# Residual add, slice weights and slice sums: two sweeps over the node tiles made into one

### What does this kernel compute?

```python
x2 = x + h                                        # h = relu(sums over edges + bias)
z  = layernorm(x2)                                # (x2 - mean) / sqrt(var + 1e-5), no gain, no offset
fx_mid = z @ W_fx + b_fx                          # 8 heads x 64
x_mid  = z @ W_x + b_x
sw = softmax((x_mid @ W_slice + b_slice) / clip(temperature, 0.1, 5.0))   # per node and head, over 64 slices
norm  = sw.sum(over nodes)
token = einsum('bhnc,bhng->bhgc', fx_mid, sw) / (norm[..., None] + 1e-5)
q, k, v = token @ W_q, token @ W_k, token @ W_v
o = softmax(q @ k.T * 64 ** -0.5) @ v             # per head, 64 slices
out = x2 + einsum('bhgc,bhng->bhnc', o, sw).reshape(N, 512) @ W_out + b_out
```

### Which lines change?

`join` and `slice_weights` become one stage, `slice_sums`. x2 is no longer normalised: the logits are computed from x2 itself with weights whose column mean is taken off (in setup, by a product with ones), and the row's 1/std is multiplied in when the bias is added on DVE. The slice sums use softmax weights scaled by 1/std, and each x2 tile carries two more columns, its mean and its standard deviation, so that the product also gives the weighted mean to take off and the plain sum of the weights. `swT` holds the scaled weights, and the output multiplies by std. Square roots and reciprocals are taken for 7 tiles at a time; the residual add runs 10 tiles ahead of the slice sums; all loops over tiles are written out. PSUM holds the four sums and one bank each for the turned h, the turned x2, the logits and the turned weights. The output loads x2 back tile by tile, and its matmuls read `swT` directly, without a copy on ACT. `acc` lives on into this stage, and setup's zeros share its memory.

```diff
+                v_at["wc"] = n[0]
...
+                dve.wait_ge(p_step, pe_at["centre"])
+                for k in range(2):
+                    link(V.scalar_tensor_tensor(out=c.wc[:, k, :], in0=pm[0][:], scalar=-1.0 / D, in1=c.wc[:, k, :],
+                                                op0=ALU.mult, op1=ALU.add))
...
+                pe.wait_ge(v_step, v_at["wc"])
+                for k in range(2):
+                    m = M(pm[0][:], ones[:], c.wc[:, k, :], start=k == 0, stop=k == 1)
+                done(m)
...
-def join(c):
-def slice_weights(c, x2, swT, p_sum, bank):
...
+GROUP = 7
+LEAD = 10
+XM = 2 * GROUP
+def slice_sums(c, swT, std, p_sum, bank):
...
+        p_h, p_xT, p_l, p_t = bank
...
+        def devs(g):
+            h = g % 2 * GROUP
+            return xm[:, h:h + GROUP, D + 1:D + 2].rearrange("p a n -> p (a n)")
+        STEPS = range(-LEAD, NT + 1)
...
+            @block.vector
+                def add(j):
+                    dve.wait_ge(x_in[j % 4], 16 * (j // 4 + 1))
+                    dve.wait_ge(h_turned, j + 1)
+                    if j >= XM:
+                        dve.wait_ge(x2_out[j % XM], 16 * (j // XM))
+                        dve.wait_ge(sum_done, j - XM + 1)
+                    V.tensor_tensor(xm[:, j % XM, 0:D], p_h[:, 0:D], x[j % 4][:], ALU.add).then_inc(x2_ready, 1)
+                    dve.wait_ge(x2_ready, j + 1)
+                    V.bn_stats(st[j % 2][:], xm[:, j % XM, 0:D]).then_inc(stat, 1)
+                    dve.wait_ge(stat, j + 1)
+                    dve.nop(nofuse=True)
+                    V.bn_aggr(xm[:, j % XM, D:D + 2], st[j % 2][:]).then_inc(var_ready, 1)
+                def invert_std(g):
+                    dve.wait_ge(std_ready, g + 1)
+                    V.reciprocal(rstd[:, g * GROUP:(g + 1) * GROUP], devs(g)).then_inc(rstd_ready, 1)
+                def soften(j):
+                    q = j % 2
                     dve.wait_ge(l_done, j + 1)
+                    dve.wait_ge(rstd_ready, j // GROUP + 1)
+                    if j >= 2:
+                        dve.wait_ge(low_ready, j - 1)
+                    V.scalar_tensor_tensor(out=logit[q][:].rearrange("p h g -> p (h g)"), in0=p_l[:],
+                                           scalar=rstd[:, j:j + 1], in1=c.wc_bias[:], op0=ALU.mult,
+                                           op1=ALU.add).then_inc(logit_ready, 1)
                     dve.wait_ge(logit_ready, j + 1)
                     V.tensor_reduce(top[q][:], logit[q][:], AX.X, ALU.max).then_inc(top_ready, 1)
+                def sums(j):
+                    q = j % 2
                     dve.wait_ge(ex_ready, j + 1)
                     V.tensor_reduce(total[q][:], ex[q][:], AX.X, ALU.add).then_inc(total_ready, 1)
                     dve.wait_ge(total_ready, j + 1)
                     V.reciprocal(inv[q][:], total[q][:]).then_inc(inv_ready, 1)
+                    dve.wait_ge(inv_ready, j + 1)
+                    if j >= 2:
+                        dve.wait_ge(sw_ready, j - 1)
+                    V.tensor_scalar(scale[q][:], inv[q][:], rstd[:, j:j + 1], None, ALU.mult).then_inc(scale_ready, 1)
+                for i in STEPS:
+                    if ends_group(i + LEAD - 1):
+                        invert_std((i + LEAD - 1) // GROUP)
+                    if is_tile(i + 1):
+                        sums(i + 1)
+                    if is_tile(i + LEAD):
+                        add(i + LEAD)
+                    if is_tile(i + 2):
+                        soften(i + 2)
             @block.gpsimd
             def _(pool):
+                def weigh(j):
+                    q = j % 2
+                    pool.wait_ge(scale_ready, j + 1)
+                    if j >= 2:
+                        pool.wait_ge(sw_turned, j - 1)
+                    nc.gpsimd.tensor_tensor(sw[q][:].rearrange("p (h g) -> p h g", h=SH), ex[q][:], wide(scale[q][:]),
+                                            ALU.mult).then_inc(sw_ready, 1)
+                def lower(j):
+                    q = j % 2
                     pool.wait_ge(top_ready, j + 1)
+                    if j >= 2:
+                        pool.wait_ge(ex_ready, j - 1)
                     nc.gpsimd.tensor_tensor(low[q][:], logit[q][:], wide(top[q][:]), ALU.subtract).then_inc(low_ready, 1)
+                for i in STEPS:
+                    if is_tile(i + 1):
+                        weigh(i + 1)
+                    if is_tile(i + 2):
+                        lower(i + 2)
             @block.scalar
             def _(act):
                 A = nc.scalar.activation
+                def rectify(b):
+                    o, w = NODE_CHUNKS[b]
+                    for a in range(2):
+                        i = A(c.acc[:, a, o:o + w], c.acc[:, a, o:o + w], ACT.Relu, bias=c.gat_b[:, 1, a:a + 1])
+                    i.then_inc(h_ready, 1)
+                def exp(j):
+                    q = j % 2
                     act.wait_ge(low_ready, j + 1)
+                    if j >= 2:
+                        act.wait_ge(sw_ready, j - 1)
                     A(ex[q][:], low[q][:], ACT.Exp).then_inc(ex_ready, 1)
+                def copy_x(j):
+                    q = j % 2
+                    act.wait_ge(x2_turned, j + 1)
+                    if j >= 2:
+                        act.wait_ge(l_done, j - 1)
+                    A(x2T[q][:].rearrange("p k n -> p (k n)"), p_xT[:, 0:D], ACT.Copy).then_inc(x2T_ready, 1)
+                def keep(j):
+                    act.wait_ge(sw_turned, j + 1)
+                    A(swT[:, :, j * P:(j + 1) * P], p_t[:].rearrange("p (k n) -> p k n", k=4),
                       ACT.Copy).then_inc(swT_ready, 1)
+                def deviate(g):
+                    act.wait_ge(var_ready, (g + 1) * GROUP)
+                    A(std[:, g * GROUP:(g + 1) * GROUP], devs(g), ACT.Sqrt, bias=c.eps[:])
+                    A(devs(g), devs(g), ACT.Sqrt, bias=c.eps[:]).then_inc(std_ready, 1)
+                rectify(0)
+                for i in STEPS:
+                    if is_tile(i + 1):
+                        exp(i + 1)
+                    if is_tile(i + 3):
+                        copy_x(i + 3)
+                    if is_tile(i - 1):
+                        keep(i - 1)
+                    if is_tile(i + LEAD + 1) and (i + LEAD + 1) % 4 == 0:
+                        rectify((i + LEAD + 1) // 4)
+                    if ends_group(i + LEAD):
+                        deviate((i + LEAD) // GROUP)
             @block.tensor
             def _(pe):
                 M, T = nc.tensor.matmul, nc.tensor.transpose
+                def turn_h(j):
+                    pe.wait_ge(h_ready, j // 4 + 1)
+                    if j >= 1:
+                        pe.wait_ge(x2_ready, j)
                     for k in range(2):
+                        t = T(p_h[:, k * P:(k + 1) * P], c.acc[:, k, j * P:(j + 1) * P], c.ident[:])
+                    t.then_inc(h_turned, 1)
+                def turn_x2(j):
+                    pe.wait_ge(x2_ready, j + 1)
+                    if j >= 1:
+                        pe.wait_ge(x2T_ready, j)
                     for k in range(2):
+                        t = T(p_xT[:, k * P:(k + 1) * P], xm[:, j % XM, k * P:(k + 1) * P], c.ident[:])
+                    t.then_inc(x2_turned, 1)
+                def logits(j):
+                    pe.wait_ge(x2T_ready, j + 1)
+                    if j >= 1:
+                        pe.wait_ge(logit_ready, j)
+                    for k in range(2):
+                        m = M(p_l[:], x2T[j % 2][:, k, :], c.wc[:, k, :], start=k == 0, stop=k == 1)
                     m.then_inc(l_done, 1)
+                def slices(j):
+                    q = j % 2
+                    n = TAIL if j == NT - 1 else P
                     pe.wait_ge(sw_ready, j + 1)
                     for s in range(4):
+                        m = M(p_sum[s][:, 0:D + 2], sw[q][0:n, s * P:(s + 1) * P], xm[0:n, j % XM, :], start=j == 0,
+                              stop=j == NT - 1)
+                    m.then_inc(sum_done, 1)
+                    if j >= 1:
                         pe.wait_ge(swT_ready, j)
                     for s in range(4):
                         t = T(p_t[:, s * P:(s + 1) * P], sw[q][:, s * P:(s + 1) * P], c.ident[:])
+                    t.then_inc(sw_turned, 1)
+                for i in STEPS:
+                    if is_tile(i + LEAD):
+                        turn_h(i + LEAD)
+                    if is_tile(i + 3):
+                        turn_x2(i + 3)
+                    if is_tile(i + 2):
+                        logits(i + 2)
+                    if is_tile(i):
+                        slices(i)
...
+                    i = V.tensor_copy(shift[:, s, :], p_sum[s][:, D:D + 2])
+                step("shift", i)
+                step("soft", V.tensor_scalar(soft[:, :, 0], shift[:, :, 1], 1e-5, None, ALU.add))
                 for s in range(4):
```

(224 more changed lines are left out.)

77 lines of the change are left out of this document (11 added, 66 removed).

### What does the profiler show before the change?

One profiled execution on the slowest core, in us unless ns is written; L12 is line 12 of the kernel. 1 busy time (PEld: TensorE's weight loads), 2 busy tenths in 40 slices (PEclk: granted clock), 3 DMA queues, 4 the chain that ended last, 5 costly groups with the idle time before them and its releaser, 6 DMA issues. The chain is left out here.

```text
span 3231.6 us, 60793 instructions
## 1 busy us (share of the span) xinstructions
PE 2107.5 (65%) x10978; PEld 1653.9 (51%) x10978; DVE 2153.9 (67%) x8249; ACT 1045.7 (32%) x2727; POOL 1867.5 (58%) x1977
## 2 busy tenths in 40 slices
PE   2899994256565656666580556665665656659979
PEld 2566663245455555555460445554554555436658
DVE  2677774477777777777752577777777777777732
ACT  0455552133333333333330233333333333413313
POOL 0122223777777777777447777777777777115413
PEclk7899997688878888788895788888888888869979
DMA  6111112444444444444224444444444444151002
GB/s 126 36 46 44 44 46 92 112 113 112 113 112 112 112 112 113 112 113 112 69 79 131 112 113 112 112 112 112 113 111 113 111 112 110 46 171 43 0 20 73
DMA packets 178781, 303.19 MB, mean 94 GB/s; under 512 B 55647, under 2 KB 121441, under 8 KB 178066
## 3 DMA queue, kind: packets, MB, share of 16 engines
q0 software_dynamic: 84864, 228.80, 26.4%
q1 hardware_dynamic: 92434, 72.56, 7.8%
q10 hardware_dynamic: 1280, 0.01, 0.0%
HBM read 268.12 MB, written 33.08 MB: 93 GB/s over the span
## 5 line engine op out<-in xcount | busy, mean ns | idle before, releaser
L800 POOL DMA_INDIRECT rows<-table,idx_now x1664 | 1580.6, 950 | 506.8 <-issue 469.7
L1133 PE MATMUL p_part<-window,scaled 128*128 128x128 f32 x6656 | 1159.1, 322 | 450.4 <-DVE scaled L942 333.8
L1133 PEld LDWEIGHTS p_part<-window,scaled 128*128 128x128 f32 x6656 | 977.4, 222 | 590.6 <-ACT acc L1060 302.5
L1060 ACT ACTIVATE acc<-p_part 128x254 f32 x1664 | 638.5, 384 | 1051.4 <-PE p_part L1133 967.0
L942 DVE TENSOR_TENSOR scaled<-rows,p_w 128x512 f32<-128x512 f32 x832 | 562.1, 676 | 23.2 <-ACT fades L1046 23.1
L952 DVE SCALAR_TENSOR_TENSOR acc<-acc,fades,p_part 128x1 f32 x3328 | 550.0, 205 | 6.1 <-issue 2.8
L938 DVE TENSOR_TENSOR window<-p_w,rel 128x256 f32<-128x256 f32 x832 | 342.8, 412 | 50.6 <-issue 27.8
L1084 PE MATMUL p_e<-ident,el 128*128 128x128 f32 x52 | 22.9, 440 | 477.8 <-ACT el L1036 477.8
L829 DVE TENSOR_TENSOR e<-p_e,er_now 128x128 f32<-128x128 f32 x52 | 15.2, 292 | 433.5 <-PE p_e L1084 433.5
L1084 PEld LDWEIGHTS p_e<-ident,el 128*128 128x128 f32 x52 | 9.4, 180 | 489.6 <-issue 489.6
L463 POOL DMA_INDIRECT er_start<-fe,start_i x49 | 49.3, 1005 | 308.0 <-DVE fe L548 308.0
(11 more groups left out here) (237 smaller groups left out, 2457.8 us busy)
## 6 DMA issues: line engine op xcount, KB each, us to landing
rows<-table,idx_now POOLq DMA_INDIRECT x1664
table<-fe SPq DMA_DIRECT2D x98, 132.0 KB, 1.8
x_rows<-jx SPq DMA_DIRECT2D x49, 128.0 KB, 2.2
x<-x_rows SPq DMA_DIRECT2D x49, 128.0 KB, 2.1
x<-in_x SPq DMA_DIRECT2D x48, 128.0 KB, 2.1
jx<-in_x SPq DMA_DIRECT2D x48, 128.0 KB, 2.4
out<-y SPq DMA_DIRECT2D x48, 128.0 KB, 1.7
dst_i<-in_dst_seq SPq DMA_DIRECT2D x52, 65.0 KB
```

What stands on the lines that cost most here:

```text
L800: nc.gpsimd.indirect_dma_start(out=rows[q][:, s, :], out_offset=None, in_=d[f"table{layer}"], in_offset=bass.IndirectOffsetOnAxis(ap=idx_n ...
L1060: A(c.acc[:, :, bass.ds(at[s % 8] + 1, P - 1)], p_part[s % RING][:, 0:2 * P].rearrange("p (a n) -> p a n", a=2)[:, :, 1:P], ACT.Copy).then ...
L1133: m = M(p_part[s % RING][:, a * P:(a + 1) * P], scaled[:, at, s % 2, a * P:(a + 1) * P], window[:, at, s % 2, :], start=True, stop=True)
```

### How long did it take before?

| | before |
|---|---|
| median time | 3233.79 us (three runs, 3233.15 to 3233.99) |
| the profiled execution: time, span | 3233.4 us, 3231.6 us |
| PE busy in the span | 2107.5 us (65%) |
| DVE busy in the span | 2153.9 us (67%) |
| POOL busy in the span | 1867.5 us (58%) |
| ACT busy in the span | 1045.7 us (32%) |
| one `norm` on DVE (L1385), mean | 897 ns |
| one `add` of `join` on DVE (L1267), mean | 421 ns |
| one `bn_stats` of `join` (L1271), mean | 421 ns |
| one biased logit on DVE (L1392), mean | 692 ns |
| one table load on ACT (L1458) | 1283 ns |
| matmuls of `output` (L1713), busy | 87.9 us of the last 93.6 us |

### What was expected?

The prediction took VectorE's chain, 5.5 us a tile against PE's 4.3, to bound the merged sweep. The sweep's +7, about 4 for centring and about 1 for attention summed to +12, or 3246 us, 8 in 10 between 3222 and 3275.

### Faster or slower?

Run time stayed within half a per cent, up by 0.32%.

The kernel with the change takes 3243.44 us (median of seven runs, 3242.36 to 3246.37) against 3233.65 us before on the same chip: 1.0032 times as long, 95% interval 1.0021 to 1.0043. It is slower by 9.8 us, where 12 had been forecast.

A forecast was written before the change was run, and what follows sets the result against it.

The forecast's parts named there:

- With PE as the limit the merged sweep would save over 40 us: Merged sweep: if PE set the pace at about 4.3 us a tile, over 40 us saved; another limit was expected.
- the alternative: Merged sweep: engines hide VectorE's chain, PE's 4.3 us a tile stays the limit, 3199 us; faster by over 0.2%: 0.17.
- One chain that VectorE sits through, 5.5 us a tile: Merged sweep: VectorE waits through one tile's maximum, subtraction, exponential and sum; with its other work 5.5 us a tile.
- Seven square-root groups with table loads, 6 us: Merged sweep: seven groups of square roots, with ScalarE's table loads, add 6 us.
- That is 284 us against 277 before: +7: Residual and slice sweeps: the merged sweep takes 284 us where the two before took 277, 7 us more.
- the first adds and logits: Start of the merged sweep, from the 2815.4 us mark: about 17 us.
- the eight tiles without an add: Merged sweep after the forty tiles: eight tiles at 4.3 us each, 34 us.
- the last tile's end: End of the merged sweep: the last sums, weights and transposes take 9 us.
- Centring adds about 4 us to the setup's serial end: Setup: taking the column mean off the weights lengthens its serial end by about 4 us.
- The attention about 1: Attention on slices, after the merged sweep: about 1 us longer.
- The output stays on PE's matmuls: Output stage: PE's matmuls remain its limit; no change in time was added to the sum.
- The clock as the way to be much slower: Merged sweep: PE's gaps could bring a lower granted clock, as 0.51 in the residual sweep; no separate chance given.

### Why was the prediction right?

The main cause of the result is the order of the calls on VectorE. In the merged sweep a tile's maximum is followed at once by the same tile's sum, and between them lie GpSimd's subtraction and ScalarE's exponential; VectorE stood still for 72.1 us in forty tiles waiting for the exponential, and the sweep that had become one took 284.36 us where the two before took 277.29. With the sums called one tile later, and nothing else changed but GpSimd's order to match, the kernel took 3191.07 us against 3243.44, 52 us less, and 42 less than the kernel before measured beside it (3233.30). Between the two profiled executions, 9.5 us apart, the sweep accounts for 7.07 us and the longer setup for 3.75; 2.15 in stages that did not change, and 2.20 and 1.27 the other way in the attention and the output, make up the rest.

- **"With PE as the limit the merged sweep would save over 40 us."** Right as a statement of what was lost: with the sums one tile later PE was busy for 160.00 of 160.00 us, 4.33 us a tile (4.3 foretold), at 3191.07 us (the alternative was priced at 3199). The merged sweep then took about 232 us, some 45 less than the two before: merging the sweeps was worth its price; the order inside gave it back.
- **"One chain that VectorE sits through, 5.5 us a tile."** Right: 5.54 us, 222.24 us for forty tiles, against 218 and 6 for the square roots foretold. The steps foretold add up to 5.50 us, though 5.46 went into the sum; the one that was furthest off is the scaled logit, 0.79 us to the maximum where 0.7 was put. The next residual add had its turned h 4.6 us before it ran, and had to stand behind the sum that waited. When that add alone was moved in front of the wait the tile took 4.39 us and the kernel 3210.12. The page "PSUM — Partial Sum Buffer" of the Trainium skill (section "Engine vs sequencer instructions") says that VectorE's queue is strictly first in, first out; the trace agrees.
- **The shape that misleads.** PE too had a steady gap, 29.1 us in forty tiles, before each product for the logits, whose PSUM bank had become single. With two banks for the logits that wait fell to 0.0 us, the tile still took 5.54 us, and the kernel 3255.77. PE then waited for VectorE at another place, 42.4 us before turning x2, whose bank had to be shared to make room, so that run alone does not settle it. But VectorE waited for PE's logits only once in the forty tiles with the change as it was, and both reorderings on VectorE, with the one bank kept, shortened the tile to 4.39 and 4.33 us. PE waited for the bank because VectorE came late, not the other way round. The page "Perfetto Trace Analysis" of the Trainium skill (section "Optimization Strategy" under "Identifying Performance Opportunities") says that such a repeating gap can mean too few buffers; here it did not.
- **"Seven square-root groups with table loads, 6 us."** Mis-sized: forty tiles at 5.54 us are 221.6 us and took 222.24, so the groups that fall into these tiles cost under 1 us; what the first group cost, ahead of the first logits, was not separated. The table loads fell into time in which ScalarE waited anyway:

```profile
3060.18 1.28 ACT L1422 ACT_TABLE_LOAD   x1
...
3061.56 0.18 DVE L1329 BATCH_NORM_AGGREGATE xm<-jst 128x2 f32<-128x6 f32 x1
...
3061.78 0.31 ACT L1422 ACTIVATE std<-xm,eps 128x7 f32<-128x7 f32 x1 [0.32 <-DVE xm L1329]
...
3062.30 1.28 ACT L1406 ACT_TABLE_LOAD   x1
...
3063.08 0.19 DVE L1333 RECIPROCAL rstd<-xm 128x7 f32<-128x7 f32 x1
...
3064.32 0.63 ACT L1406 ACTIVATE ex<-low 128x512 f32<-128x512 f32 x1 [0.73 <-POOL low L1383]
```

  These are ScalarE, and VectorE's aggregate and reciprocal, at a group's end in the kernel with the change. The load for the square root ran at 3060.18, before the aggregate it needs (3061.56); the one for the exponential was over at 3063.58, while the exponential had to wait for GpSimd until 3064.32 all the same. In the kernel with the add moved into the wait, where the aggregate came after the maximum, the two square roots and the load for the exponential cost 1.77 us a group.
- **"That is 284 us against 277 before: +7."** The sum met the measured 284.36 and 277.29, but so closely by luck. The forty tiles took about 3.6 us more than their 218 and the square roots about 5.4 less than their 6; the first adds and logits took 18.15 for 17, the eight tiles without an add 35.24 for 34, the last tile's end 8.73 for 9. Over the whole kernel, +9.5 in the trace against +12, the misses in the attention, the output and the unchanged stages offset one another in part.
- **"Centring adds about 4 us to the setup's serial end."** Right: 3.75 us between the two traces, 4.0 us when it was left out (99.49 to 95.53).
- **"The attention about 1."** Wrong in sign: 2.20 us less. The extra operations on VectorE are there, but before the change this stage did not wait for VectorE: its first product with a loaded weight came 9.4 us after the sweep's end, held by the DMA of the last weight, and now comes after 8.6 us, held by VectorE. The rest is 1.4 us shorter. About half of it is the copy of the slice weights on ScalarE that stood ahead of the output's first matmul (0.68 us from its start, 3138.01, to that matmul, 3138.69) and is gone. The other half is PE's clock: the products that form the tokens ran at a granted 0.58 where it was 0.50 before, 7.5 us for 8.3. With the sums called one tile later they took 8.3 us again and the whole stage 44.6, so that half can't be put down to the change.
- **"The output stays on PE's matmuls."** Right, and 1.27 us shorter: 86.7 us of matmuls without a gap against 87.9. The difference lies at the stage's start: in the first and second 5 us PE's granted clock was 0.64 and 1.00, against 0.50 and 0.88 before. The other kernels with this output took 86.8 to 87.5 us for these matmuls, so not all of it belongs to the change.
- **Not foretold:** 2.15 us in the encoding and the edge passes, whose instructions are the same. From the encoding's first statistics to the last update of the edge passes, the six profiled executions of this study lie between 2719.3 us (the kernel before) and 2723.8, and the five with the merged sweep between 2719.6 and 2723.8, so this is within what such a stretch varies by and isn't put down to the change.
- **The clock as the way to be much slower** did not come: 0.99 was granted over the forty tiles, with PE busy for 85% of them.

### What carries over to other kernels?

When stages are merged, write down for each engine the order in which it visits the tiles, and look for a result that the same engine needs back from others right after it gave it away: such a round trip becomes part of the period, though no engine is full (here PE was busy for 85% of it and the others for less). Put another tile's work between the two, as the kernel before had it. A gap on the busiest engine in front of a buffer says only that the buffer came free late; before adding buffers, follow who was late in freeing it.

### What did the runs show of the hardware?

A switch of ScalarE's function table cost its load alone: in the kernel with the add moved into the wait, the 1.28 us load began 0.02 us after the square roots ended (2865.57 and 0.29, then 2865.88), and the exponential 0.01 us after the load ended (2867.17). The page "ScalarE: Activation LUTs" of the Trainium skill (section "What ACT_TABLE_LOAD costs") counts a drain of about 1.38 us beside the load; no such gap shows here, and the measurement decides. And the load did not wait for what the instruction behind it waited for: at 3060.18 us in the kernel with the change it began 1.4 us ahead of the aggregate that its square root needed (3061.56), so that a switch can be free where ScalarE waits anyway, as the square-root groups showed in that kernel.
